# One block for the first node stage and the edges' marks, x in seven pieces, gathered rows of 132 words

**Trace summary.** How to read it: one execution, slowest core, us unless ns; L and a number is a source line. 1 busy time by engine, 2 the same in 40 slices (tenths; PEclk the granted TensorE clock), 3 DMA queues, 4 the chain that set the end, 5 groups by cost and what they waited for, 6 DMA issues and landing times. The chain is left out here.

```text
span 9830.7 us, 131825 instructions
## 1 busy us (share of the span) xinstructions
PE 5245.4 (53%) x29478; PEld 4593.5 (47%) x29478; DVE 6401.5 (65%) x17553; ACT 1724.4 (18%) x3125; POOL 7203.4 (73%) x6460
## 2 busy tenths in 40 slices
PE   1344433335555555555555388888888544444443
PEld 1333333334444444555555377777777433333333
DVE  3677667676677777666666588888888533333334
ACT  0222222222222222111111111111111200000001
POOL 1777777772788888888888477777777577777775
PEclk8555555556555555555555599999999655555555
DMA  4545555442667776777777522222222222222221
GB/s 107 128 120 129 130 128 121 118 118 64 107 108 111 112 110 108 109 113 112 108 109 111 109 56 56 57 57 57 56 57 56 55 53 53 53 53 53 53 53 52
DMA packets 1090599, 865.16 MB, mean 88 GB/s; under 512 B 408696, under 2 KB 925183, under 8 KB 1089702
## 3 DMA queue, kind: packets, MB, share of 16 engines
q0 software_dynamic: 386880, 430.42, 25.5%
q1 hardware_dynamic: 672844, 320.61, 14.4%
q10 hardware_dynamic: 30412, 108.93, 3.3%
HBM read 709.41 MB, written 149.81 MB: 87 GB/s over the span
## 5 line engine op out<-in xcount | busy, mean ns | idle before, releaser
L1304 POOL DMA_INDIRECT sums<-sumrows,index x1612 | 2523.2, 1565 | 676.2 <-issue 300.4
L683 POOL DMA_INDIRECT rows<-table,index x1612 | 1605.4, 996 | 697.6 <-issue 485.4
L1641 POOL DMA_INDIRECT rows<-table,index x1612 | 1521.8, 944 | 569.8 <-issue 490.0
L1445 POOL DMA_INDIRECT rows<-table,index x1612 | 1541.4, 956 | 513.1 <-issue 389.1
L1699 PE MATMUL psS<-hot,rows 128*128 128x128 f32 x3224 | 824.7, 438 | 1207.5 <-issue 1136.5
L1272 PE MATMUL psX<-same,hotW 128*128 128x128 f32 x3224 | 811.1, 431 | 979.6 <-DVE hotW L1175 979.2
L1699 PEld LDWEIGHTS psS<-hot,rows 128*128 128x128 f32 x3224 | 717.6, 328 | 1314.6 <-issue 1260.3
L1674 DVE TENSOR_TENSOR ACC<-ACC,psS 128x128 f32 x1612 | 465.1, 289 | 1200.0 <-PE psS L1699 1086.6
L1272 PEld LDWEIGHTS psX<-same,hotW 128*128 128x128 f32 x3224 | 702.0, 321 | 1101.3 <-DVE hotW L1175 1100.3
L1281 PE MATMUL psV<-win,mix 128*128 128x129 f32 x3224 | 795.9, 423 | 346.4 <-ACT mix L1238 341.3
L1536 PEld LDWEIGHTS psS<-hot,mid 128*128 128x128 f32 x6448 | 868.2, 196 | 36.7 <-issue 4.4
(11 more groups left out here) (305 smaller groups left out, 9352.1 us busy)
## 6 DMA issues: line engine op xcount, KB each, us to landing
win<-table SPq DMA_DIRECT2D x1612, 64.5 KB
srow<-src_f SPq DMA_DIRECT2D x403, 256.0 KB, 4.3
rows<-table,index POOLq DMA_INDIRECT x4836, 2.5
HN<-rel_f ACTq DMA_DIRECT2D x102, 512.0 KB
relB<-rel_f ACTq DMA_DIRECT2D x102, 512.0 KB, 4.4
er<-limbs SPq DMA_DIRECT2D x1632, 3.0 KB
sums<-sumrows,index POOLq DMA_INDIRECT x1612
ACC<-edge_marks SPq DMA_DIRECT2D x204, 96.0 KB
```

The lines of the kernel that those rows point to most:

```text
L683: nc.gpsimd.indirect_dma_start(out=rows[:, r, k, :], out_offset=None, in_=table0[:, :], in_offset=bass.IndirectOffsetOnAxis(ap=index[:, n ...
L1304: nc.gpsimd.indirect_dma_start(out=sums1[u][:, :], in_=sums[:, s, u, :], in_offset=None, compute_op=ALU.add, out_offset=bass.IndirectOffse ...
L1445: nc.gpsimd.indirect_dma_start(out=rows[:, n % R, u, :], out_offset=None, in_=table2[:, :], in_offset=bass.IndirectOffsetOnAxis(ap=index[: ...
L1641: nc.gpsimd.indirect_dma_start(out=rows[:, n % R, u, :], out_offset=None, in_=table3[:, :], in_offset=bass.IndirectOffsetOnAxis(ap=index[: ...
```

**Starting point.**

| | us |
|---|---|
| median of three runs | 9835.19 (9830.17 to 9844.72) |
| profiled execution | 9832.5 |
| its span, first to last instruction | 9830.7 |

**Computes.**

```python
h = jnp.maximum(_layernorm(x, axis=-1), 0.0)
h = (h @ W).reshape(-1, H, F)            # H = 4, F = 32
el = (h * attn_l).sum(-1)                # score of a node as a source, 4 words
er = (h * attn_r).sum(-1)                # score of a node as a target, 4 words
e = jax.nn.leaky_relu(el[src] + er[dst], 0.2)
emax = jax.ops.segment_max(e, dst, num_segments=N)
ee = jnp.exp(e - emax[dst])
denom = jax.ops.segment_sum(ee, dst, num_segments=N)
alpha = ee / denom[dst]
rst = jax.ops.segment_sum(h[src] * alpha[:, :, None], dst, num_segments=N)
...
x = x + batch_norm((rst.reshape(-1, D) + bias) @ Wo + bo)
```

**Patch.**

`node_stage`, `load0` and `prepare0` go. Their work moves into the block of the marks, written as a pipeline like `join`: x is loaded in seven pieces, each with a semaphore of its own, by SP; ScalarE loads weights, constants and half of the edges' numbers. The pipeline's buffers lie in `ACC`, where the marks are made later, so VectorE does the casts, ranks and marks after the last piece. The table's rows lose the four words of `er`, which go to a tile of their own (`target`) for the limbs. The store of `edge_marks` is the one store that the block doesn't wait for; only `flags(0)` on SP and VectorE's list in the edge stage still wait for it. The diff, cut to its core:

```diff
-W0 = 2 * H + C
+W0 = H + C
...
-    table0 = dram("table0", [NPAD, W0])
+    table0 = dram("table0", [TN * P, W0])
...
+        s_ranked = pool_sems("s_ranked", 1)[0]
...
-        def node_stage(L, width, table, load, n_load, prepare, ones=0, extra=None, scale=None, clear=False, limbs=None):
...
-node_stage(0, W0, table0, load0, 3, prepare0, limbs=limbs0)
...
+space = ACC[:, :, :].rearrange("p b n -> p (b n)")
+centred = space[:, 0:2 * TG * C].rearrange("p (r t c) -> p r t c", r=2, t=TG)
+turned = space[:, 2 * TG * C:4 * TG * C].rearrange("p (r t c) -> p r t c", r=2, t=TG)
+junk = space[:, 4 * TG * C:5 * TG * C].rearrange("p (t c) -> p t c", t=TG)
+TAB = space[:, 5 * TG * C:5 * TG * C + SLOTS * TG * W0].rearrange("p (r t c) -> p r t c", r=SLOTS, t=TG)
...
+    @block.sync
+    def _(sp):
+        for g in range(steps):
+            end = min((g + 1) * TG, TN - 1)
+            sp.dma_start(X[:, g * TG:end, :], a["x"][g * TG * P:end * P, :].rearrange("(t p) c -> p t c", p=P)).then_inc(s_x[g], 16)
+        sp.wait_ge(s_pad, 1)
+        sp.dma_start(X[0:N - (TN - 1) * P, TN - 1, :], a["x"][(TN - 1) * P:N, :]).then_inc(s_x[steps - 1], 16)
+        sp.dma_start(dcol_i[:, :], a["dst_cols"]).then_inc(s_in, 16)
+        sp.dma_start(first_i[:, :], a["dst_first"].to_broadcast([P, T])).then_inc(s_in, 16)
+        sp.dma_start(scol_i[:, :], a["src_cols"]).then_inc(s_in, 16)
+        sp.dma_start(D0[:, :], a["dst_first"]).then_inc(s_in, 16)
+        for g in range(steps):
+            sp.wait_ge(s_done, g + 1)
+            sp.dma_start(table0[g * TG * P:(g + 1) * TG * P, :].rearrange("(t p) c -> p t c", p=P), TAB[:, g % SLOTS, :, :]).then_inc(s_tab[g % SLOTS], 16)
+        sp.wait_ge(s_limbs, 1)
+        sp.dma_start(limbs0[0:TN * P, :].rearrange("(t p) c -> p t c", p=P), LIMB[:, :, :, :].rearrange("p t l h -> p t (l h)")).then_inc(s_out, 16)
+        sp.dma_start(limbs0[TN * P:NPAD, :], LIMB[:, 0, :, :].rearrange("p l h -> p (l h)")).then_inc(s_out, 16)
+        sp.wait_ge(s_float, 1)
+        sp.dma_start(flat(src_f), src_v[:, :]).then_inc(s_small, 16)
+        sp.wait_ge(s_rel, 1)
+        sp.dma_start(rel_f.rearrange("(p t) e -> p t e", p=TP), rel[:, :, :]).then_inc(s_ranked, 16)
+        sp.wait_ge(s_rowm, 1)
+        sp.dma_start(tile_marks, rowm[:, :]).then_inc(s_small, 16)
+        sp.wait_ge(s_marks, 1)
+        sp.dma_start(edge_marks.rearrange("(p t) m -> p t m", p=TP), marks.rearrange("p t k e -> p t (k e)")).then_inc(s_marked, 16)
+        for r in range(SLOTS):
+            sp.wait_ge(s_tab[r], 16 * uses(steps, SLOTS, r))
+        sp.wait_ge(s_out, 32)
+        sp.wait_ge(s_small, 32)
+        sp.wait_ge(s_ranked, 16)
+    @block.scalar
+    def _(act):
+        act.dma_start(WT[:, 0:C], a["L0_gnn_W"]).then_inc(s_w, 16)
+        for i, name in enumerate(("L0_gnn_attn_l", "L0_gnn_attn_r")):
+            row = a[name].rearrange("h f -> (h f)").unsqueeze(0)
+            act.dma_start(WX[:, i * C:(i + 1) * C], row.to_broadcast([P, C])).then_inc(s_w, 16)
+        act.dma_start(K[:, :], a["consts"]).then_inc(s_const, 16)
+        act.dma_start(edge_i[:, :, :], a["dst_rows"].rearrange("(p t) e -> p t e", p=TP)).then_inc(s_edge, 16)
+        act.dma_start(src_i[:, :], flat(a["src_rows"])).then_inc(s_in, 16)
+        first, final = a["dst_first"], a["dst_last"]
+        full = (BATCHES - 1) * B0
+        act.dma_start(ends_i[:, 0, :], first.rearrange("o (c t) -> (o c) t", t=B0)).then_inc(s_ends, 16)
+        act.dma_start(ends_i[:, 1, :], final.rearrange("o (c t) -> (o c) t", t=B0)).then_inc(s_ends, 16)
+        act.wait_ge(s_none, 1)
+        act.dma_start(ends_i[1:BATCHES, 2, :], final[:, B0 - 1:B0 - 1 + full].rearrange("o (c t) -> (o c) t", t=B0)).then_inc(s_ends, 16)
+        act.dma_start(ends_i[0:1, 2, 1:B0], final[:, 0:B0 - 1]).then_inc(s_ends, 16)
+        act.dma_start(ends_i[0:BATCHES - 1, 3, :], first[:, 1:1 + full].rearrange("o (c t) -> (o c) t", t=B0)).then_inc(s_ends, 16)
+        act.dma_start(ends_i[BATCHES - 1:BATCHES, 3, 0:B0 - 1], first[:, full + 1:T]).then_inc(s_ends, 16)
+        act.wait_ge(s_tiny, 1)
+        for g in range(steps):
+            act.wait_ge(s_hn, g + 1)
+            if g:
+                act.wait_ge(s_std, g)
+            for i in range(TG):
+                at = g * TG + i
+                done = nc.scalar.activation(junk[:, i, :], centred[:, g % 2, i, :], ACT.Square, accum_out=RSTD[:, at:at + 1])
+            done.then_inc(s_sq, 1)
+            act.wait_ge(s_t, g + 1)
+            if g > 1:
+                act.wait_ge(s_prod, g - 1)
+            nc.scalar.activation(turned[:, g % 2, :, :], psT[:, g % 2, 0:TG, :], ACT.Relu).then_inc(s_turned, 1)
+            act.wait_ge(s_sq, g + 1)
+            nc.scalar.activation(RSTD[:, tiles(g)], RSTD[:, tiles(g)], ACT.Sqrt, bias=tiny[:, 0:1], scale=1.0 / C).then_inc(s_std, 1)
...
+        def centre(g):
+            dve.wait_ge(s_x[g], 32 if g == steps - 1 else 16)
+            link(nc.vector.reduce_sum(mean[:, tiles(g)], X[:, tiles(g), :], axis=AX))
+            link(nc.vector.tensor_scalar(mean[:, tiles(g)], mean[:, tiles(g)], 1.0 / C, None, ALU.mult))
+            if g > 1:
+                dve.wait_ge(s_t, g - 1)
+                dve.wait_ge(s_sq, g - 1)
+            nc.vector.tensor_tensor(centred[:, g % 2, :, :], X[:, tiles(g), :], mean[:, tiles(g)].unsqueeze(2).to_broadcast([P, TG, C]), ALU.subtract).then_inc(s_hn, 1)
+        def store(g):
+            dve.wait_ge(s_std, g + 1)
+            link(nc.vector.reciprocal(RSTD[:, tiles(g)], RSTD[:, tiles(g)]))
+            dve.wait_ge(s_prod, g + 1)
+            if g >= SLOTS:
+                dve.wait_ge(s_tab[g % SLOTS], 16 * (g // SLOTS))
+            by = RSTD[:, tiles(g)].unsqueeze(2)
+            nc.vector.tensor_tensor(target[:, tiles(g), :], psM[:, 0:TG, W0:W], by.to_broadcast([P, TG, H]), ALU.mult)
+            nc.vector.tensor_tensor(TAB[:, g % SLOTS, :, :], psM[:, 0:TG, 0:W0], by.to_broadcast([P, TG, W0]), ALU.mult).then_inc(s_done, 1)
+        centre(0)
+        dve.wait_ge(s_w, 48)
+        for i in range(2):
+            part = WX[:, i * C:(i + 1) * C]
+            link(nc.vector.tensor_tensor(part, WT[:, 0:C], part, ALU.mult))
+            done = nc.vector.reduce_sum(WT[:, C + i * H:C + (i + 1) * H], part.rearrange("p (h f) -> p h f", h=H), axis=AX)
+        done.then_inc(s_w, 1)
+        for g in range(1, steps):
+            centre(g)
+            store(g - 1)
+        store(steps - 1)
+        dve.wait_ge(s_done, steps)
+        link(nc.vector.tensor_copy(LIMB[:, :, 0, :], target[:, :, :]))
+        link(nc.vector.tensor_tensor(rest[:, :, :], target[:, :, :], LIMB[:, :, 0, :], ALU.subtract))
+        link(nc.vector.tensor_copy(LIMB[:, :, 1, :], rest[:, :, :]))
+        link(nc.vector.tensor_tensor(rest[:, :, :], rest[:, :, :], LIMB[:, :, 1, :], ALU.subtract))
+        nc.vector.tensor_copy(LIMB[:, :, 2, :], rest[:, :, :]).then_inc(s_limbs, 1)
+        dve.wait_ge(s_in, 16 * 5)
...
+        for r in range(SLOTS):
+            dve.wait_ge(s_tab[r], 16 * uses(steps, SLOTS, r))
...
+        lowered(marks[:, :, 2:4, :], marks[:, :, 4:6, :]).then_inc(s_marks, 1)
+    @block.tensor
+    def _(pe):
+        pe.wait_ge(s_const, 16)
+        def turn(g):
+            pe.wait_ge(s_hn, g + 1)
+            if g > 1:
+                pe.wait_ge(s_turned, g - 1)
+            for i in range(TG):
+                done = nc.tensor.transpose(psT[:, g % 2, i, :], centred[:, g % 2, i, :], ident)
+            done.then_inc(s_t, 1)
+        turn(0)
+        pe.wait_ge(s_w, 49)
+        for g in range(steps):
+            if g + 1 < steps:
+                turn(g + 1)
+            pe.wait_ge(s_turned, g + 1)
+            if g:
+                pe.wait_ge(s_done, g)
+            for i in range(TG):
+                done = nc.tensor.matmul(psM[:, i, 0:W], turned[:, g % 2, i, :], WT[:, :], start=True, stop=True)
+            done.then_inc(s_prod, 1)
...
+            if n == 0:
+                sp.wait_ge(s_marked, 16)
...
-        sp.wait_ge(s_marked, 64)
...
-        act.wait_ge(s_marked, 64)
-        act.wait_ge(s_ready, 1)
...
-        dve.wait_ge(s_marked, 64)
+        dve.wait_ge(s_marked, 16)
...
-        dve.sem_inc(s_ready, 1)
...
-        pe.wait_ge(s_ready, 1)
```

More of the change, by code:

```diff
@@ L451, in _ @@
                                 products(g)
-        def load0(sp, WT, WX, s_w):
-            sp.dma_start(WT[:, 0:C], a["L0_gnn_W"]).then_inc(s_w, 16)
-            for i, name in enumerate(("L0_gnn_attn_l", "L0_gnn_attn_r")):
-                row = a[name].rearrange("h f -> (h f)").unsqueeze(0)
-                sp.dma_start(WX[:, i * C:(i + 1) * C], row.to_broadcast([P, C])).then_inc(s_w, 16)
-        def prepare0(link, WT, WX):
-            for i in range(2):
-                part = WX[:, i * C:(i + 1) * C]
-                link(nc.vector.tensor_tensor(part, WT[:, 0:C], part, ALU.mult))
-                link(nc.vector.reduce_sum(WT[:, C + i * H:C + (i + 1) * H], part.rearrange("p (h f) -> p h f", h=H), axis=AX))
```

(29 more changed lines are left out.)

249 lines of the change are left out of this document (51 added, 198 removed).

**Outcome.** Faster: a run takes 0.66% less time than it did.

The changed kernel takes 9770.45 us (median of four runs, 9764.64 to 9774.57) beside 9836.24 for the kernel before on the same chip: a ratio of 0.9934, with a 95% interval of 0.9922 to 0.9946. That is 65.8 us less, where 57.4 were forecast. The execution shown here, 9774.57 us with a span of 9772.8, is the slowest of the four.

What follows compares the result with a forecast made beforehand. GpSimd's gathers were taken to bound the kernel, so a first gather at 149.5 instead of 206.9 us saves 57.4: 9835.2 - 57.4, rounded 9778 us. The forecast's own range was 9759 to 9798; with rivals, 9726 to 9806.

Steps and rivals of the forecast that it cites:

- The frame: Whole program: GpSimd's gathers set the edge stage's pace, so moving the first gather moves everything after it by as much.
- The steps: Node-stage pipeline, store to store: a chain through VectorE's order, five steps of 9.0 us, last store ending at 71.
- The lower end of 7.8: Pipeline step: 7.8 us instead of 9.0 if the product takes the later node stage's time.
- VectorE's remaining list: After the pipeline: limbs, casts, ranks and marks take 23 us, none beside the chain, so marks are made at 94.3.
- The backlog in SP's queue: Before the marks' store: limb stores, src_f and rel_f may still drain in SP's queue, taken as 1.7 us.
- The drain: Marks' store, which holds the index lists behind it: 45.6 us alone plus 5 for ScalarE's fetches of ranks, 51 taken.
- The first store: Pipeline start: first piece of x loaded in some 8.5 us, no extra wait for constants, first store done at 21.2 us.
- The marks hold nothing up: Rival on the index lists: they pass the marks on ten idle engines; gain of 107 us, 9728; chance 0.12.
- The start is late: Rival before the first gather: held issues or stores, full fetches or long steps lose 30 us, 9808; chance 0.13.
- Odd rows slow the gather: Rival on 528-byte gathers: 60 ns more each lengthens the edge stage by 96 us, 9874; chance 0.05.
- The page rule weighed there: Index lists behind the marks: a later, smaller DMA may finish before an earlier one, so the lists would come at once.

Runs made afterwards that it cites:

- e3: The kernel before, with only the gathered rows cut from 136 to 132 words: 9828.78 us beside 9827.44 for the kernel before, ratio 0.9998.
- e1: The changed kernel run once more, unaltered, as the base of the first series: 9768.09 us beside 9827.44 for the kernel before, ratio 0.9939.
- e5: The changed kernel, with the first two index lists issued on ScalarE's queue ahead of its fetches of ranks, instead of by SP: 9750.54 us, ratio 0.9916 to the kernel before.
- e8: The changed kernel with first lists on ScalarE's queue, marks stored as 96 + 6 partitions and centring ahead of the store before: 9736.19 us, ratio 0.9903.
- e9: The changed kernel, with the first two index lists loaded in the first block into a tile of their own: 9729.49 us, ratio 0.9894 to the kernel before.
- e2: The changed kernel, with table rows of 136 words again instead of 132: 9757.96 us, ratio 0.9933 to the kernel before.
- e4: The changed kernel, with the block's wait for the marks' store put back: 9762.62 us, ratio 0.9937 to the kernel before.
- e10: The changed kernel with first lists loaded in the first block, marks stored as 96 + 6 partitions and centring ahead of the store before: 9711.12 us, ratio 0.9875.
- e6: The changed kernel, with the marks stored in two transfers of 96 and 6 partitions instead of one of 102: 9745.43 us, ratio 0.9914 to the kernel before.
- e7: The changed kernel, with VectorE centring piece g+2 ahead of store g: 9752.87 us, ratio 0.9923 to the kernel before.

**Why the prediction was right.**

**The frame.** A shift of the first gather is a shift of the program: this held in all eleven runs within 9 us. What lies behind the first gather is not quite constant: from the first gather to the last it is 2094 and 2096 us in the two profiles of the old kernel (e3 is one) and 2099 to 2106 in all eleven of the changed one, and the rest of the program, from the last gather on, takes 7514 to 7534, in no such order. That the edge stage would stay 2096 us long was thus not quite right. Forecast were 149.5 us for the first gather and 57.4 for the gain; measured, 138.7 and 65.8. The 10.8 us between the first gathers have four terms.

- *The steps.* Five steps of 9.0 us, and 4.9 for the last product and store, were to end at 71. The steps took 8.23, the last store ended at 65.7: 5.3 us less. The term that was mis-sized is the product: 3.54 was taken from the node stage before, where it ran alone, while six of the seven products here show 2.41 to 3.38 us (the timeline row at 40.93: 2.85) and begin as the turn ends. The five of the steps take 3.0 on average, which is 0.5 of the 0.8 us between 9.0 and 8.23; the last takes 1.86. The lower end of 7.8, worked out with the later stage's product, was nearer to 8.23 than the value taken.
- *VectorE's remaining list*: 23 us forecast, 88.65 - 65.71 = 22.9 measured.
- *The backlog in SP's queue*: 1.7 us taken, none found. The marks were made at 88.65 and issued at 88.68.
- *The drain*: 51 us forecast, of which 45.6 alone and 5 for the fetches. Measured 49.2 (51.0 in e1), 46.9 alone, so 2.4 to 4.1 for the fetches. Then 0.8 us to the first gather, where 2.5 were counted.

**Two errors that cancelled.** The first store was to end at 21.2 and ended at 20.84, but not by the path described. x came at 5.10 and not at 8.5 (by size alone the prediction's own rows give 13.61 x 448 / 816 = 7.5). Then VectorE waited 3.17 us for the attention rows, until 10.69, and TensorE for the constants until 13.26, where the prediction had counted no wait. The constants landed 10.8 us after their issue (22.4 in the earlier trace rows), about when the second piece would have been centred by the forecast.

**A hit that is luck.** The profiled execution was to take 9775 us and took 9774.57. But its first gather came 10.8 us before the forecast; the edge stage was 7.0 us longer and the rest of the program 3.2 us longer than in the profile before, neither of them in the sum, and together they took the 10.8 back. The median of the runs, 7.6 us under the forecast of 9778, says more of how near the sum was.

**The rivals.** *The marks hold nothing up* fell: 138.3 us of wait for the list, and e5 and e8 show the hold on the other queue as well. *The start is late* fell for this kernel, with the first store where it was expected; e9 shows that ScalarE's issues can make it so. *Odd rows slow the gather* fell by e2 and e3. The page rule weighed there (completion "not FIFO per issuing engine", in the Trainium skill's page DMA: Bandwidth & Descriptors, section Queues, rings and completion order) was read too widely there: the page says it of a later DMA on one engine beside an earlier one's fifteen others. The lists have packets on the six engines with the marks as well (e5), so the rule does not let them by, and on this trace they came when the marks were through. The same section says that an engine takes turns between the queues it has work for, packet by packet; e5's packets agree with it, one of 128 bytes and one of 49152 in turn.

**What carried the gain, and what did not.** The pipeline did, with its start under the loads: the node stage ended earlier, and the lists were issued at 90.88 instead of 204.23, although the marks are now made last. The narrower rows (e2, e3) and the removed wait (e4) did not show in the time. The change left nearly as much again on the table, as e10 shows: some 47 us of drain in front of the gathers, of which e6 takes away about half and e9 all, but for a later end of the block, and the order on VectorE (e7).

**Open.** The gathers' stage is 2094 to 2106 us long in these profiles, shortest in the two of the old kernel, and not by row width (528 bytes in e3, 544 in e2). The 12 us lie in the gathers' own time, 1604 us in e3 and 1616 in e9, while GpSimd's idle time from the first gather to the last is 491 us in every one of the profiles. Part of it is gathers of 1.10 to 1.15 us: 1 and 2 of them in the old kernel's profiles, 24 to 38 in the changed one's. Why there are more was not settled. Nor was it settled why the products are shorter here than in the old node stage. The granted clock of TensorE alone does not tell: here a product takes 2.41 us at a mean granted clock of 0.74, 2.85 at 0.62 and 3.38 at 0.50 (1.2 GHz), but the first one 3.21 at 1.00 (2.4 GHz), and in the old node stage 3.54 us stand at 1.00 and at 0.50 alike.

**What to carry to other kernels.**

Where an engine sets the pace of a long stage from its first instruction on, find what that first instruction waits for and load it before anything long is put in front of it: taking a long transfer out of a barrier is worth nothing when the next small load meets the same transfer in the DMA engines. Look at the share of DMA engines that a long store keeps busy, since a partition count of 102 instead of 96 + 6 nearly doubled this one's time. In a pipeline written by hand, follow one step through all engines: two entries of VectorE's list in the other order were worth 13.6 us.

**What the runs showed of the hardware.**

**Issues on ScalarE's queue are not free for ScalarE.** With two more loads beside its twelve, ScalarE went on to its first square at 18.81 us (e9) and 18.46 (e10), and not at 10.05 as in the profile after (10.4 to 12.0 in e1, e2 and e4 to e8); in e10's timeline:

```profile
4.12 3.79 ACTq L427 DMA_DIRECT2D first_index<-in_src_batches  x2
...
11.26 3.88 ACTq L434 DMA_DIRECT2D ends_i<-in_dst_last  x1
...
18.46 1.28 ACT L444 ACT_TABLE_LOAD   x1 [18.46 <-issue]
```

The loads behind the two lists stretched: the fourth of the six for `ends_i` shows 3.88 us here, 0.33 in the changed kernel. In e9, where these two lists of 16 KB are all that is new in the first block, the chain's first store comes 7.1 us later (26.87, 19.73 in the profile after).

**Some gathers take twice their time.** Beside VectorE's one-hots, a gather of 944 ns can take 1.97 us; in the timeline after:

```profile
144.03 4.63 DVE L189 TENSOR_TENSOR HN<-K,REL 128x1024 f32<-128x1024 f32 x4
...
146.38 1.97 POOL L670 DMA_INDIRECT rows<-table,index  x1 [0.30 <-issue]
```

Of the 1612 gathers, 90 are over 1.15 us and cost 76 us more than the median together; the kernel before has 82 and 73 us. In all thirteen profiles every gather over 1.15 us, 80 to 93 of them, lies over one of VectorE's one-hots in time, though about half of the gathers that do so stay under 1.15 us. That VectorE's operation is the cause was not tried: no run changes the one-hots.
